# A four-layer graph network: GpSimd's indirect DMAs written out, with 128-row scatters, a byte mask and two gather buffers per group

## The chip, the core and the metric

One core of a Trainium2 chip runs the whole kernel. The metric is device time in microseconds, the median of three runs. Engines: PE (TensorE), DVE (VectorE), ACT (ScalarE), POOL (GpSimd) and SP (SyncE, which only issues DMAs here).

## The reference

100,000 nodes with 128 float32 features, 25,000 edges sorted by destination. Four layers follow each other, each with a residual and a layer norm:

```python
edge_index = jnp.stack([src, dst])
x = _layernorm(x + _L0_gnn_ref(x, L0_gnn_W, L0_gnn_b, src, dst, 100000), axis=-1)
x = _layernorm(x + _L1_gnn_ref(edge_index, x), axis=-1)
x = _layernorm(x + _L2_gnn_ref(x, W1, b1, W2, b2, W3, b3, edge_index), axis=-1)
x = _layernorm(x + _L3_gnn_ref(x, edge_attr_3, edge_weight, src, dst, 100000, ...), axis=-1)
```

Layer 0 is a mean over neighbours and one matrix (SAGE), layer 1 three unweighted propagations, layer 2 three GCN layers and one more propagation, layer 3 an equivariant message layer with a small network on the edge weights. All of them rest on one pattern: gather the source rows of the edges, and add them up by destination (`segment_sum`).

## The kernel before

Nodes without an incoming edge go through the layers by themselves. So the kernel computes every node as if it had none ("node rows", 100,000 of them), and separately the 25,000 rows of the edges' sources and destinations, where the sums matter. An edge table holds one row per edge; a table for each round lies in HBM.

**Tiling.** P = 125 rows fill the partitions, J = 4 such tiles are a group (C = 500 rows), two groups A and B (`b` = 0, 1) are a pair; 25 pairs cover the edges, 100 pairs the nodes. A stage named "preparation" first compares neighbouring destinations and writes `mask` (1 where a row goes on with the run of the row before), counts the runs, and finds for each edge's source the row in the edge table that holds that node's result (`slot_or_zero`, `slot_or_local`), or where the result goes in the output (`out_row`, N where it goes nowhere).

**Rounds.** Rounds 0 to 8 go over the 25 pairs of edges. Each gathers rows with indirect DMAs on POOL, PE transposes them to columns, DVE adds up runs with one scan of the mask and the values (L1498), PE transposes back, and ACT and DVE finish the rows, which SP stores to the next round's table. Rounds 0, 1, 2, 4, 5 and 6 carry node rows beside the edges; rounds 3 and 7 don't. Round 0 gathers 8 + 8 tiles a pair (source rows and destination rows straight from `x`), rounds 1 to 7 gather 8. Round 8 gathers 8, computes the messages, and scatters 8 result tiles a pair to the output. A round starts when the stores of the round before have landed.

**POOL's program** (L541 to L669). `gather` (L559) issues J indirect DMAs, one for each tile of 128 partitions: their destination `g_src_all[b]` or `g_dst_all[b]` has 128 partitions, of which PE reads 125. Since the rounds are loops (`pool.Fori`, two pairs a turn), the index columns of a pair are first copied to a fixed place, `iw` (`indices`, L566), by POOL itself; `iw` has two sides, so the copy for the next pair stands before group B's gathers. A group's gathers wait until PE has transposed that buffer's last content (`x_T`, `e_T` or `xg_T`, two groups before). In a loop such a wait compares a semaphore with a register (`wait_own`, L249). In round 8 `targets` (L645) copies eight columns of `out_row` to `ow` when the scatters before the last have landed, waits for that copy, and `scatter8` (L633) issues eight scatters of 125 rows out of `e_out`, each group's four after DVE has written it (`e_rdy`). Row numbers of N are dropped by the scatter's bounds check. The order in a turn is: gathers of pair k, targets and scatters of pair k - 2.

**Waiting on POOL.** PE's `edge_in`, `x_to_cols` (L728, L774) and in round 8 `gathered` (L932) wait for the landing counts `got_src[b]`, `got_dst[b]`. DVE's `result` (L1723) waits for the scatters of the pair before (`put_fin[b]`), since there is one `e_out` for each b.

Of the kernel before, what the change touches and what calls it, by code (L numbers as in the profile page):

```python
# [22 lines left out]
BF16 = mybir.dt.bfloat16  # L23
I32 = mybir.dt.int32
# [5 lines left out]
P = 125  # L30
J = 4
# [47 lines left out]
def gnn_kernel(nc, a, out):  # L79
    with ExitStack() as ctx:  # L80
# [23 lines left out]
        mask = sb("mask", [128, E], BF16)  # L104
# [3 lines left out]
        src_i = sb("src_i", [P, T], I32)  # L108
        dst_i = sb("dst_i", [P, T], I32)
# [36 lines left out]
        iw_all = pair_of("iw", [128, 4 * J], I32)  # L146
        iw = [t[0:P] for t in iw_all]
        g_src_all = pair_of("g_src", [128, J, D])
        g_dst_all = pair_of("g_dst", [128, J, D])
        g_src = [t[0:P] for t in g_src_all]  # L150
        g_dst = [t[0:P] for t in g_dst_all]
# [23 lines left out]
        self_in = [g_dst, loc[1], loc[2]]  # L175
# [10 lines left out]
        e_out = pair_of("e_out", [P, J, D])  # L186

        work = pair_of("work", [128, 5, 512])
        ow = pair_of("ow", [P, 2 * J], I32)
# [27 lines left out]
        def flat(t):  # L217
# [7 lines left out]
            "u_step z_step z_step2 u_step2 ow_rdy rad_one u_var u_std u_scl x_out_rdy loc1_ps loc1_sb loc2_ps loc2_sb v_rdy "  # L225
# [3 lines left out]
            "xg_T xg_sb up_ps msg msg_step mid_T mid_sb1 mid_sb2 msgo_ps run_T idx"  # L229
        ).split()}  # L230
        got_src = pair_sem("got_src")
        got_dst = pair_sem("got_dst")
# [126 lines left out]
        def _(sp):  # L359
# [3 lines left out]

            setup(src_i[:, :], a["src_pt"])
# [177 lines left out]
        def _(pool):  # L542
            pool.memset(ident[:, :], 0.0).then_inc(s["setup_pool"], 1)
# [7 lines left out]
            for t in iw_all:  # L551
                pool.memset(t[:, :], 0).then_inc(s["setup_pool"], 1)
            pool.wait_ge(s["setup_pool"], 6)
# [12 lines left out]
            def indices(r, k, q):  # L566

                index = src_i if r == 0 else slot_or_zero if r < 4 else slot_or_local
                pair = bass.ds(k * 2 * J, 2 * J)
                pool.tensor_copy(iw[q][:, 0:2 * J], index[:, pair]).then_inc(s["idx"], 1)  # L570
                if r == 0:
                    pool.tensor_copy(iw[q][:, 2 * J:4 * J], dst_i[:, pair]).then_inc(s["idx"], 1)

            def indices_there(r, k):
                wait_own(pool, s["idx"], 2 * (k + 1) if r == 0 else (r + 1) * PAIRS + k + 1)

            def body(r, k, q, more=True):


                G = 2 * (r * PAIRS + k)  # L580
                indices_there(r, k)
                for b in range(2):

                    def from_src():
                        gather(g_src_all[b], a["x"] if r == 0 else table[r - 1], iw_all[q][:, b * J:(b + 1) * J],
                               got_src[b])
# [4 lines left out]
                    wait(pool, "e_T", G + b - 2, sep=True)  # L591
                    if b and more:
                        indices(r, k + 1, 1 - q)
                    if r == 0:
                        gather(g_dst_all[b], a["x"], iw_all[q][:, (2 + b) * J:(3 + b) * J], got_dst[b])
                    else:
                        from_src()

            for r in range(ROUNDS - 1):
# [4 lines left out]
                indices(r, 0, 0)  # L604
                if r:
# [9 lines left out]
                body(r, PAIRS - 2, 1)  # L615
                body(r, PAIRS - 1, 0, more=False)
# [3 lines left out]
            indices(8, 0, 0)  # L620
# [4 lines left out]
            def gather8(k, q, more=True):  # L625
                indices_there(8, k)
                for b in range(2):
                    wait(pool, "xg_T", 2 * k + b - 2, sep=True)
                    if b and more:
                        indices(8, k + 1, 1 - q)  # L630
                    gather(g_src_all[b], table[7], iw_all[q][:, b * J:(b + 1) * J], got_src[b])

            def scatter8(k, q):  # L633

                wait_own(pool, s["ow_rdy"], k + 1)
# [9 lines left out]
            def targets(k, q):  # L645
                for b in range(2):
                    wait_dma(pool, put_fin[b], k - 1, 16 * J, sep=True)
# [1136 lines left out]
```

## Time and profile before

| | us |
|---|---|
| median of 3 runs (4206.62 to 4208.88) | 4208.48 |
| the profiled execution | 4204.47 |
| its span, first to last instruction | 4202.7 |
| PE, DVE, ACT, POOL busy in it | 3025.0, 3180.7, 2329.7, 2345.9 |

The mean granted clock of PE is 0.786 of full speed. In the span of 4202.7 us the preparation takes the first 304 us (to the first scan of round 0), and the nine rounds follow one another. Busy times are sums over stages in which different engines are full, so they are to be read round by round. POOL counts as busy while it makes the descriptors of an indirect DMA; what it says as "issue" is idle time of the engine in which no semaphore was being waited for. An indirect DMA's busy time is not its transfer: the rows land after it.

### The profile page before, as it was taken

Reading aid. Unit: us, or ns where it says so; the run is one execution under the profiler, and the core shown is the slowest. Engines: PE = TensorE matmul, PEld = TensorE weight load, DVE = VectorE, ACT = ScalarE, POOL = GpSimd, SP = SyncE. Lnnn points to the kernel's source line nnn. Section 1 sums busy time; section 2 is a strip of 40 time slices with the busy share of each in tenths; the row PEclk is TensorE's granted clock in tenths of the full one; section 3 lists DMA queues with packets and bytes.
Section 4 is the critical chain, followed back from the end, with each engine's and each line's share of the span. In section 5 each row is a group of like instructions: output and inputs, shape, how many; then the busy total and the mean of one; then the engine's idle time right before and its main releaser. Section 6 shows DMA issues by size and latency. Waiting matters only on the chain. (4 is left out here: it accounts for less than half of the span.)

```text
span 4202.7 us, 82094 instructions
## 1 busy us (share of the span) xinstructions
PE 3025.0 (72%) x16150; PEld 2283.9 (54%) x16150; DVE 3180.7 (76%) x10386; ACT 2329.7 (55%) x5908; POOL 2345.9 (56%) x2486
## 2 busy tenths in 40 slices
PE   5988878778878872222788878888998555566664
PEld 5986666656656652122566656664554555344443
DVE  7888888879989986878788878883333888656555
ACT  0007777767767774445798979894444566211111
POOL 2017777656656655554555455544554655577777
PEclk8559999999999995555999999995555555667776
DMA  4426666676667668876565556554444788333332
GB/s 96 91 64 178 184 187 185 184 161 149 147 129 150 148 138 149 163 163 145 145 163 154 152 146 164 153 152 114 122 121 118 198 212 212 104 83 87 82 84 68
DMA packets 803472, 592.96 MB, mean 141 GB/s; under 512 B 96806, under 2 KB 718283, under 8 KB 803404
## 3 DMA queue, kind: packets, MB, share of 16 engines
q1 hardware_dynamic: 723404, 449.52, 38.6%
q0 software_dynamic: 80000, 142.72, 18.6%
q8 instruction: 20, 0.33, 0.0%
q14 instruction: 48, 0.39, 0.0%
HBM read 342.79 MB, written 250.40 MB: 141 GB/s over the span
## 5 line engine op out<-in xcount | busy, mean ns | idle before, releaser
L561 POOL DMA_INDIRECT g_src<-table,iw x1600 | 1618.0, 1011 | 1053.0 <-issue 479.5
L1498 DVE TENSOR_TENSOR_SCAN run<-mask,run,ps_e 128x500 f32<-128x500 f32 (+1 forms) x275 | 344.0, 1251 | 139.2 <-PE ps_e L679 114.0
L684 PE MATMUL ps_r<-ident,run 128*125 128x128 f32 x600 | 127.3, 345 | 435.1 <-DVE run L1498 432.5
L986 ACT ACTIVATE x_out<-v_sb,u_nb,u_rs 125x128 f32<-125x128 f32 x1000 | 411.5, 494 | 0.0
L561 POOL DMA_INDIRECT g_src<-in_x_dram,iw x200 | 211.3, 1057 | 315.0 <-PE ps_xT L679 255.3
L679 PE MATMUL ps_e<-ident,g_src 125*128 125x125 f32 x1300 | 243.6, 320 | 184.7 <-DMA g_src<-table,iw 184.7
L684 PEld LDWEIGHTS ps_r<-ident,run 128*125 128x125 f32 x600 | 97.4, 231 | 498.4 <-DVE run L1498 386.8
L679 PEld LDWEIGHTS ps_e<-ident,g_src 125*128 125x128 f32 x1300 | 181.2, 167 | 305.7 <-issue 179.7
L812 PE MATMUL ps_h<-x2T,w_gcn 128*128 128x500 f32 x500 | 265.3, 613 | 57.1 <-ACT x2T L986 42.6
L640 POOL DMA_INDIRECT out_dram<-e_out,ow x200 | 241.9, 1209 | 96.5 <-issue 86.5
L690 PEld LDWEIGHTS ps_h<-w_gcn,h2T 128*125 128x125 f32 x2000 | 255.0, 192 | 66.1 <-issue 63.2
L1447 DVE BATCH_NORM_STATS2 z_st<-z_sb 125x6 f32<-125x128 f32 x1000 | 217.2, 280 | 73.0 <-ACT z_sb L986 73.0
L690 PE MATMUL ps_h<-w_gcn,h2T 128*125 128x128 f32 x2000 | 269.1, 279 | 0.8 <-issue 0.8
L690 PE MATMUL ps_z<-w_sage_self,xT 128*125 128x128 f32 x2000 | 261.0, 273 | 11.4 <-ACT xT L986 11.4
L823 PE MATMUL ps_h<-h1T,w_gcn 128*128 128x500 f32 x500 | 254.5, 590 | 11.2 <-ACT h1T L986 10.4
L690 PEld LDWEIGHTS ps_z<-w_sage_self,xT 128*125 128x125 f32 x2000 | 241.0, 188 | 22.9 <-ACT xT L986 11.8
L986 ACT ACTIVATE e<-ps_e,col_dv 125x128 f32<-125x128 f32 x500 | 142.4, 371 | 181.2 <-PE ps_e L690 181.1
L561 POOL DMA_INDIRECT g_dst<-in_x_dram,iw x200 | 207.6, 1038 | 57.7 <-issue 53.5
L986 ACT ACTIVATE xdT<-ps_e 128x500 f32<-128x500 f32 x100 | 58.3, 583 | 311.2 <-PE ps_e L679 311.2
L1566 DVE TENSOR_TENSOR e<-e,b_row 125x512 f32<-125x512 f32 x150 | 100.5, 670 | 164.3 <-ACT e L986 164.3
L1447 DVE BATCH_NORM_STATS2 u_st<-v_sb 125x6 f32<-125x128 f32 x1000 | 218.1, 281 | 8.5
L690 PEld LDWEIGHTS ps_e<-w_gcn,xdT 128*125 128x125 f32 x1000 | 138.2, 213 | 158.5 <-DVE xdT L1505 158.5
(250 smaller groups left out, 8101.5 us busy)
## 6 DMA issues: line engine op xcount, KB each, us to landing
table<-e_out SPq DMA_DIRECT2D x400, 224.0 KB
g_dst<-table SPq DMA_DIRECT2D x300, 224.0 KB
x_in<-in_x_dram SPq DMA_DIRECT2D x200, 224.0 KB
out_dram<-x_out SPq DMA_DIRECT2D x200, 224.0 KB
table<-loc SPq DMA_DIRECT2D x150, 224.0 KB
loc<-table SPq DMA_DIRECT2D x150, 224.0 KB
g_src<-table,iw POOLq DMA_INDIRECT x1600
work<-in_dst_ext_dram SPq DMA_DIRECT2D x50, 250.5 KB
```

The source lines that it names most:

```text
L561: pool.indirect_dma_start(out=dst[:, j, :], out_offset=None, in_=src, in_offset=bass.IndirectOffsetOnAxis(ap=index[:, j:j + 1], axis=0)).t ...
L640: pool.indirect_dma_start(out=out, out_offset=bass.IndirectOffsetOnAxis(ap=ow[q][:, i:i + 1], axis=0), in_=e_out[b][:, j, :], in_offset=No ...
L679: i = nc.tensor.transpose(ps[bank][:, j * P:(j + 1) * P], src(j), ident[0:P, 0:P])
L684: i = nc.tensor.transpose(rows(bank)[:, j, :], src[:, j * P:(j + 1) * P], ident[:, :])
L690: i = mm(rows(bank)[:, j, :], lhs[:, j * P:(j + 1) * P], w, start=(j == 0 if bias is not None else True), stop=bias is None, skip_group_ch ...
L812: mm(ps["h1"][:, 0:C], w_gcn[0][:, :], x2T[b][:, :], start=True, stop=True).then_inc(s["h1_ps"], 1)
L823: mm(ps["h2"][:, 0:C], w_gcn[1][:, :], h1T[b][:, :], start=True, stop=True).then_inc(s["h2_ps"], 1)
L986: return nc.scalar.activation(out_, in_, func, bias=bias, scale=scale)
L1447: q.inc(v.bn_stats(sts[:, j, :], x[:, j, :]))
L1498: v.tensor_tensor_scan(run[b][:, :], mask[:, bass.ds(g * C, C)], xT[b][:, :] if r == 0 else ps[e_bank(r, b)][:, 0:C], run[1 - b][:, C - 1: ...
L1566: v.tensor_tensor(e2[b][:, :, :], e1[b][:, :, :], b4(b_row[r - 3][0:P, :]), ALU.add).then_inc(s["e_biased"], 1)
```

## The change

Five things change.

1. The index columns live in tiles of 128 partitions (`index_of`), whose last rows are set ahead of loading: 0 for gathers, N for the scatter target. Gathers and scatters read a column of them directly; `iw`, `ow`, `indices`, `targets` and their semaphores go. Seven memsets on POOL fill those rows and those of `e_out`, and SP's first load waits for them.
2. POOL's rounds are written out for all pairs: no loops, and every wait compares with a constant.
3. Each group has two gather buffers, used by even and odd pairs (`q`), with a landing semaphore for each; a group's gathers wait for the transpose four groups before, not two. Round 8 uses the first one alone and waits as before.
4. A scatter takes 128 rows of `e_out_all` instead of 125.
5. `mask` has one byte an element instead of two, which makes room for the buffers.

```diff
-        mask = sb("mask", [128, E], BF16)
+        mask = sb("mask", [128, E], U8)
...
-        slot_or_zero = sb("slot_or_zero", [P, T], I32)
-        slot_or_local = sb("slot_or_local", [P, T], I32)
-        out_row = sb("out_row", [P, T], I32)
+        index_of = {n: sb(f"index_{n}", [128, T], I32)
+                    for n in ("src", "dst", "slot_or_zero", "slot_or_local", "out_row")}
+        src_i, dst_i, slot_or_zero, slot_or_local, out_row = (t[0:P, :] for t in index_of.values())
...
-        g_src_all = pair_of("g_src", [128, J, D])
-        g_dst_all = pair_of("g_dst", [128, J, D])
+        g_src_all = [pair_of(f"g_src{b}", [128, J, D]) for b in range(2)]
+        g_dst_all = [pair_of(f"g_dst{b}", [128, J, D]) for b in range(2)]
...
-        e_out = pair_of("e_out", [P, J, D])
+        e_out_all = pair_of("e_out", [128, J, D])
+        e_out = [t[0:P] for t in e_out_all]
...
+        def landed(eng, sm, r, k, q):
+
+            uses = ((PAIRS + 1 - q) // 2) * r
+            eng.wait_ge(sm[q], (k - q) * (8 * J) + 16 * J * (uses + 1))
...
+            sp.wait_ge(s["pads"], 7)
             setup(src_i[:, :], a["src_pt"])
...
+            for n, t in index_of.items():
+                pool.memset(t[96:128, :], N if n == "out_row" else 0).then_inc(s["pads"], 1)
+            for t in e_out_all:
+                pool.memset(t[96:128, :, :], 0.0).then_inc(s["pads"], 1)
+            pool.wait_ge(s["pads"], 7)
...
-            def indices(r, k, q):
...
-            def body(r, k, q, more=True):
-
+            def column(index, g):
+                return index_of[index][:, g * J:(g + 1) * J]
+
+            def body(r, k):
 
                 G = 2 * (r * PAIRS + k)
-                indices_there(r, k)
+                q = k % 2
+                index = "src" if r == 0 else "slot_or_zero" if r < 4 else "slot_or_local"
                 for b in range(2):
...
+                    g = 2 * k + b
                     if r == 0:
-                        wait(pool, "x_T", G + b - 2, sep=True)
...
+                        wait(pool, "x_T", G + b - 4)
+                        gather(g_src_all[b][q], a["x"], column(index, g), got_src[b][q])
+                        wait(pool, "e_T", G + b - 4)
+                        gather(g_dst_all[b][q], a["x"], column("dst", g), got_dst[b][q])
                     else:
-                        from_src()
+                        wait(pool, "e_T", G + b - 4)
+                        gather(g_src_all[b][q], table[r - 1], column(index, g), got_src[b][q])
...
-                body(r, 0, 0)
-                with pool.Fori(0, (PAIRS - 3) // 2) as step:
-                    for i in (1, 2):
-                        body(r, step * 2 + i, i % 2)
...
+                for k in range(PAIRS):
+                    body(r, k)
...
+            def gather8(k):
                 for b in range(2):
...
+                    wait(pool, "xg_T", 2 * k + b - 2)
+                    gather(g_src_all[b][0], table[7], column("slot_or_local", 2 * k + b), got_src[b][0])
+
+            def scatter8(k):
+
                 for b in range(2):
-                    wait(pool, "e_rdy", 2 * (8 * PAIRS + k) + b, sep=True)
+                    wait(pool, "e_rdy", 2 * (8 * PAIRS + k) + b)
+                    target = column("out_row", 2 * k + b)
                     for j in range(J):
-                        i = b * J + j
                         pool.indirect_dma_start(
-                            out=out, out_offset=bass.IndirectOffsetOnAxis(ap=ow[q][:, i:i + 1], axis=0),
-                            in_=e_out[b][:, j, :], in_offset=None, bounds_check=N - 1,
+                            out=out, out_offset=bass.IndirectOffsetOnAxis(ap=target[:, j:j + 1], axis=0),
+                            in_=e_out_all[b][:, j, :], in_offset=None, bounds_check=N - 1,
                             oob_is_err=False).then_inc(put_fin[b], 16)
...
+            for k in range(PAIRS):
+                gather8(k)
+                if k >= 2:
+                    scatter8(k - 2)
             for k in (PAIRS - 2, PAIRS - 1):
-                targets(k, k % 2)
-                scatter8(k, k % 2)
+                scatter8(k)
...
-                        wait_dma(pe, got_dst[b], k + 1, 16 * J)
-                        to_cols("e", lambda j: g_dst[b][:, j, :]).then_inc(s["e_T"], 1)
+                        landed(pe, got_dst[b], r, k, q)
+                        to_cols("e", lambda j: g_dst[b][q][:, j, :]).then_inc(s["e_T"], 1)
```

On POOL, in the loop of round 0, one pair stands like this before (the rows in brackets name the semaphores waited for; `cols` stands for a wait on a register):

```order
L561 DMA g_src<-in_x_dram,iw 128x128 [waits x_T,cols]
L561 DMA g_src<-in_x_dram,iw 128x128 x3
L561 DMA g_dst<-in_x_dram,iw 128x128 [waits e_T,cols]
L561 DMA g_dst<-in_x_dram,iw 128x128 x3
L561 DMA g_src<-in_x_dram,iw 128x128 [waits x_T,cols]
L561 DMA g_src<-in_x_dram,iw 128x128 x3
L570 ISA [waits e_T,cols]
L570 COPY iw<-src_i 125x8
L572 REGISTER_ALU
L572 COPY iw<-dst_i 125x8
L561 DMA g_dst<-in_x_dram,iw 128x128 x4
```

The changed program has the same pair without copies and register steps; the waits name the same semaphores, two groups further back, and the number in a name is the group's. On POOL, round 0, one pair written out:

```order
L567 DMA g_src_0<-in_x_dram,index_src 128x128 [waits x_T]
L567 DMA g_src_0<-in_x_dram,index_src 128x128 x3
L567 DMA g_dst_0<-in_x_dram,index_dst 128x128 [waits e_T]
L567 DMA g_dst_0<-in_x_dram,index_dst 128x128 x3
L567 DMA g_src_1<-in_x_dram,index_src 128x128 [waits x_T]
```

The first two pairs of it, 32 gathers instead of 16, stand ahead of the first such wait. On POOL, in the loop of round 8, one pair's step before (`put_fin` counts landed scatters):

```order
L561 DMA g_src<-table,iw 128x128 [waits xg_T,cols]
L561 DMA g_src<-table,iw 128x128 x3
L570 ISA [waits xg_T,cols]
L570 COPY iw<-slot_or_local 125x8
L561 DMA g_src<-table,iw 128x128 x4
L255 REGISTER_ALU
L648 ISA [waits cols,put_fin_1,put_fin_0]
L648 COPY ow<-out_row 125x8
L255 ISA [waits ow_rdy,cols]
L640 DMA out_dram<-e_out,ow 100000x128 [waits e_rdy,cols]
L640 DMA out_dram<-e_out,ow 100000x128 x3
```

And on POOL, round 8, the same step in the changed program:

```order
L567 DMA g_src_0<-table,index_slot_or_local 128x128 [waits xg_T]
L567 DMA g_src_0<-table,index_slot_or_local 128x128 x3
L621 DMA out_dram<-e_out,index_out_row 100000x128 [waits e_rdy]
L621 DMA out_dram<-e_out,index_out_row 100000x128 x3
L621 DMA out_dram<-e_out,index_out_row 100000x128 [waits e_rdy]
```

The copies of `iw` and `ow` are gone, and with them POOL's wait for its own copy (`ow_rdy`) and for landed scatters (`put_fin`); what is left to wait for is PE's transpose and DVE's result.

## Rows read from the trace of the kernel before

**Rows 1.** Windows by round (0, 1, 4, 6, 8): us, busy by engine, PEclk, DMA.

```profile
core 0: us, PE busy (x) PEld busy (x) DVE busy (x) ACT busy (x) POOL busy (x), PEclk, DMA share, GB/s
304.40:847.30 542.90, 430.34 (x2887) 340.49 (x2887) 436.43 (x1712) 388.05 (x967) 406.89 (x423) 0.98 0.65 181
847.30:1212.50 365.20, 301.61 (x1916) 229.09 (x1916) 327.63 (x1200) 265.49 (x604) 212.68 (x225) 0.98 0.68 148
...
2001.40:2420.90 419.50, 353.77 (x2300) 266.22 (x2300) 364.36 (x1250) 365.21 (x1000) 213.89 (x225) 0.98 0.56 154
...
2840.10:3243.70 403.60, 382.45 (x1039) 198.69 (x1039) 140.66 (x190) 189.77 (x531) 195.27 (x225) 0.52 0.44 117
...
3594.40:4202.70 608.30, 364.98 (x1400) 264.01 (x1400) 353.84 (x1150) 92.06 (x200) 443.48 (x449) 0.71 0.30 83
```

**Rows 2.** Groups of POOL, 308.5 to 827 us: busy us, mean ns | idle before, releasers.

```profile
L561 POOL DMA_INDIRECT g_src<-in_x_dram,iw x188 | 199.6, 1062 | 62.7 <-issue 55.8 <-PE ps_xT L679 6.3 <-PE ps_e L679 0.6
L561 POOL DMA_INDIRECT g_dst<-in_x_dram,iw x188 | 193.9, 1031 | 54.1 <-issue 50.2 <-POOL iw L572 3.1 <-PE ps_xT L679 0.9
```

**Rows 3.** Timeline of POOL, round 0: start us, us, instruction [idle before <-releaser].

```profile
308.54 0.94 POOL L561 DMA_INDIRECT g_src<-in_x_dram,iw  x1 [5.72 <-PE ps_xT L679]
...
825.62 0.94 POOL L561 DMA_INDIRECT g_dst<-in_x_dram,iw  x1 [0.30 <-issue]
```

**Rows 4.** Groups of POOL, 3594 to 4157.5 us (round 8 to its last gather).

```profile
L640 POOL DMA_INDIRECT out_dram<-e_out,ow x176 | 213.2, 1211 | 85.6 <-issue 77.9 <-DMA out_dram<-e_out,ow 6.7 <-POOL ow L648 1.0
L561 POOL DMA_INDIRECT g_src<-table,iw x200 | 191.9, 960 | 86.8 <-issue 80.1 <-PE ps_e L679 6.1 <-DVE e_out L1457 0.6
```

**Rows 5.** Timeline of PE, one pair of round 8.

```profile
3772.82 0.65 PE L679 MATMUL ps_e<-ident,g_src 125*128 125x125 f32 x4 [1.26 <-DMA g_src<-table,iw]
...
3777.82 1.07 PE L679 MATMUL ps_e<-ident,g_src 125*128 125x125 f32 x4 [2.46 <-DMA g_src<-table,iw]
...
3796.13 0.65 PE L679 MATMUL ps_e<-ident,g_src 125*128 125x125 f32 x4 [2.64 <-DMA g_src<-table,iw]
```

**Rows 6.** Timeline of POOL, an index copy in round 0.

```profile
512.09 0.39 POOL L570 COPY iw<-src_i 125x8 int32 x1
...
512.77 0.97 POOL L561 DMA_INDIRECT g_dst<-in_x_dram,iw  x1 [0.15 <-POOL iw L572]
```

**Rows 7.** Timeline of DVE, the first scans of pairs 2 and 4 in round 0.

```profile
339.09 1.23 DVE L1498 TENSOR_TENSOR_SCAN run<-mask,run,xT 128x500 f32<-128x500 bf16 x1
...
378.61 1.33 DVE L1498 TENSOR_TENSOR_SCAN run<-mask,run,xT 128x500 f32<-128x500 f32 x1
```

**Rows 8.** Timeline of POOL and DVE, the end of round 8.

```profile
4156.14 0.94 POOL L561 DMA_INDIRECT g_src<-table,iw  x1 [0.30 <-issue]
...
4196.10 1.19 POOL L640 DMA_INDIRECT out_dram<-e_out,ow  x1 [0.30 <-issue]
...
4170.54 1.27 DVE L1457 TENSOR_SCALAR e_out<-e,e_mv,e_rs 125x128 f32<-125x128 f32 x4
...
4181.11 1.11 DVE L1457 TENSOR_SCALAR e_out<-e,e_mv,e_rs 125x128 f32<-125x128 f32 x4
```

**Rows 9.** DMA queues (packets, MB, share), 3755.79 to 3766.3 and 500 to 540 us.

```profile
q0 software_dynamic: 560, 0.40, 16.3%
...
q0 software_dynamic: 903, 1.86, 17.5%
```

**Rows 10.** Timeline of POOL at the start.

```profile
0.76 0.20 POOL L543 MEMSET ident<- 128x128 f32 x1 [0.29 <-POOLq L1773]
...
19.29 0.44 POOL L570 COPY iw<-src_i 125x8 int32<-125x8 int32 x1 [17.14 <-DMA mb<-in_mlp_b_dram]
```

**Rows 11.** Waits of POOL, 3594 to 4157.5 us: us in total, times, longest.

```profile
POOL out_dram L640 <- issue: 77.9, 153, 3.2
```

**Rows 12.** One line's instructions (ns min/median/max), and a group of DVE.

```profile
L1498 DVE TENSOR_TENSOR_SCAN run<-mask,run,ps_e x275: 1221/1254/1257, 856.5 to 3574.0; 128x500 f32<-128x500 f32 x129, 128x500 f32<-128x500 bf16 x9
...
L1498 DVE TENSOR_TENSOR_SCAN run<-mask,run,xT x50: 1227/1259/1330, 304.4 to 829.3; 128x500 f32<-128x500 f32 x44, 128x500 f32<-128x500 bf16 x6
...
L1354 DVE TENSOR_TENSOR mask<-work 128x500 int32 x48 | 32.6, 679 | 15.9 <-DVE col_j L1386 14.4 <-DMA work<-in_src_dram 1.5
```

More of the change, by code:

```diff
@@ L23 @@
 BF16 = mybir.dt.bfloat16
+U8 = mybir.dt.uint8
 I32 = mybir.dt.int32
@@ L144, in gnn_kernel @@
         eps_col = sb("eps_col", [128, 3])
-        iw_all = pair_of("iw", [128, 4 * J], I32)
-        iw = [t[0:P] for t in iw_all]
-        g_src_all = pair_of("g_src", [128, J, D])
-        g_dst_all = pair_of("g_dst", [128, J, D])
-        g_src = [t[0:P] for t in g_src_all]
-        g_dst = [t[0:P] for t in g_dst_all]
+        g_src_all = [pair_of(f"g_src{b}", [128, J, D]) for b in range(2)]
+        g_dst_all = [pair_of(f"g_dst{b}", [128, J, D]) for b in range(2)]
+        g_src = [[t[0:P] for t in ts] for ts in g_src_all]
+        g_dst = [[t[0:P] for t in ts] for ts in g_dst_all]
         x_in = pair_of("x_in", [P, J, D])
@@ L174, in gnn_kernel @@
         run_self = xdT
-        self_in = [g_dst, loc[1], loc[2]]
+        self_in = [[g_dst[b][0] for b in range(2)], loc[1], loc[2]]
         e1 = pair_of("e1", [P, J, D])
@@ L228, in gnn_kernel @@
             "rad_sq rad_x rad_exp rad_rdy m1_ps m1_sb m2_ps m2_sb m3_ps m3_sb "
-            "xg_T xg_sb up_ps msg msg_step mid_T mid_sb1 mid_sb2 msgo_ps run_T idx"
+            "xg_T xg_sb up_ps msg msg_step mid_T mid_sb1 mid_sb2 msgo_ps run_T pads"
         ).split()}
-        got_src = pair_sem("got_src")
-        got_dst = pair_sem("got_dst")
+        got_src = [pair_sem(f"got_src{b}") for b in range(2)]
+        got_dst = [pair_sem(f"got_dst{b}") for b in range(2)]
         got_x = pair_sem("got_x")
@@ L550, in _ @@
                       allow_small_or_imprecise_dtypes=True).then_inc(s["setup_pool"], 1)
-            for t in iw_all:
-                pool.memset(t[:, :], 0).then_inc(s["setup_pool"], 1)
-            pool.wait_ge(s["setup_pool"], 6)
+            pool.wait_ge(s["setup_pool"], 4)
             pool.affine_select(out=ident[:, :], in_=ident[:, :], compare_op=ALU.not_equal, fill=1.0,
@@ L603, in _ @@
                     pool.wait_ge(s["setup_out"], 7 * 16)
-                indices(r, 0, 0)
-                if r:
                     for b in range(2):
@@ L623, in _ @@
                 pool.wait_ge(put_x[b], LOAD * (PAIRS + NODE_PAIRS))
-            def gather8(k, q, more=True):
-                indices_there(8, k)
+            def gather8(k):
                 for b in range(2):
[L628 to L635, printed above, removed]
+                    wait(pool, "xg_T", 2 * k + b - 2)
+                    gather(g_src_all[b][0], table[7], column("slot_or_local", 2 * k + b), got_src[b][0])
@@ L643, in scatter8 @@
                             oob_is_err=False).then_inc(put_fin[b], 16)
-            def targets(k, q):
-                for b in range(2):
-                    wait_dma(pool, put_fin[b], k - 1, 16 * J, sep=True)
-                pool.tensor_copy(ow[q][:, :], out_row[:, bass.ds(k * 2 * J, 2 * J)]).then_inc(s["ow_rdy"], 1)
-            gather8(0, 0)
-            targets(0, 0)
-            gather8(1, 1)
-            gather8(2, 0)
-            scatter8(0, 0)
-            def step8(k, q, more=True):
-                gather8(k, q, more)
-                targets(k - 2, q)
-                scatter8(k - 2, q)
@@ L660, in _ @@
-            with pool.Fori(0, (PAIRS - 5) // 2) as step:
-                for i in (3, 4):
-                    step8(step * 2 + i, i % 2)
-            step8(PAIRS - 2, 1)
-            step8(PAIRS - 1, 0, more=False)
+            for k in range(PAIRS):
+                gather8(k)
+                if k >= 2:
+                    scatter8(k - 2)
             for k in (PAIRS - 2, PAIRS - 1):
-                targets(k, k % 2)
-                scatter8(k, k % 2)
+                scatter8(k)
             for b in range(2):
@@ L698, in _ @@
             last_first = {3: 6 * PAIRS - 1, 6: 2 * (PAIRS + NODE_PAIRS) - 1}
-            pe.wait_ge(s["setup_pool"], 7)
+            pe.wait_ge(s["setup_pool"], 5)
             pe.wait_ge(s["cols"], 1)
@@ L726, in body @@
                 K = r * PAIRS + k
+                q = (k if isinstance(k, int) else part.like) % 2
                 def edge_in(b):
@@ L745, in edge_in @@
                         wait(pe, "scan", G - before)
-                    wait_dma(pe, got_src[b], K + 1, 16 * J)
-                    to_cols(e_bank(r, b), lambda j: g_src[b][:, j, :]).then_inc(s["e_T"], 1)
+                    landed(pe, got_src[b], r, k, q)
+                    to_cols(e_bank(r, b), lambda j: g_src[b][q][:, j, :]).then_inc(s["e_T"], 1)
                     if r in (4, 5, 6):
@@ L781, in x_to_cols @@
                     if r == 0:
-                        wait_dma(pe, got_src[b], k + 1, 16 * J)
-                        to_cols("xT", lambda j: g_src[b][:, j, :]).then_inc(s["x_T"], 1)
+                        landed(pe, got_src[b], r, k, q)
+                        to_cols("xT", lambda j: g_src[b][q][:, j, :]).then_inc(s["x_T"], 1)
                     else:
@@ L1286, in _ @@
             dve.wait_ge(s["setup_in"], n_setup_in[0])
-            dve.wait_ge(s["setup_pool"], 7)
+            dve.wait_ge(s["setup_pool"], 5)
+            dve.wait_ge(s["pads"], 7)
             st.inc(v.tensor_copy(tf[:, :, :, :], dst_tile[:, :, :, :]))
```

28 lines of the change are left out of this document (3 added, 25 removed).

## The prediction

> **What bounds the kernel now.** I read first the busy time of each engine round by round [rows 1]: the nine rounds have different limits, so a share of the whole span says little. Look in that view for the engine that fills its stretch. In round 1 DVE is busy 327.6 of 365.2 us, in round 4 ACT and DVE 365.2 and 364.4 of 419.5, in round 6 PE 382.5 of 403.6; GpSimd (POOL) has 200 gathers in each and is busy 195 to 214 us. Only rounds 0 and 8 have 400 indirect DMAs, and there POOL is high: 406.9 of 542.9 us and 443.5 of 608.3.
>
> Then POOL's own groups in those two rounds. Look at the idle time before them: in round 0 the 376 gathers from 308.54 us on are busy 199.6 + 193.9 us and idle 62.7 + 54.1 us before, nearly all of it "issue" [rows 2], the gap of 0.30 us that stands between any two [rows 3]. So nothing keeps POOL waiting: it issues back to back, 376 gathers in 825.62 + 0.94 - 308.54 = 518.0 us [rows 3], 22.04 us for a pair's 16. Round 0 runs at POOL's rate, though POOL shows as 75% busy. Round 8 is the same: 176 scatters and 200 gathers up to the last gather, idle 85.6 + 86.8 us, again issue but for 6.1 us on PE [rows 4]. PE in turn waits for what POOL brings, twice in a pair: 2.46 and 2.64 us in the one shown [rows 5].
>
> **The change part by part.** All sums are against the profiled execution, 4204.47 us (span 4202.7); the median, 4208.48, lies 4.0 above it.
>
> *Second gather buffer, round 0.* POOL may now be four groups ahead instead of two. Before the wait at 308.54 us it has issued 24 gathers of round 0; now it will have issued 40, for 16 more go out while the mask is still being prepared and POOL would rest. The wait that ends at 308.54 is for the same transpose as before. So 360 gathers are left instead of 376. *Index copies, round 0:* at the copies the next gather starts 0.68 us after the last one ended (512.09 to 512.77 [rows 6]), elsewhere 0.30: 0.38 us a pair less, 22.04 - 0.38 = 21.66. Then 360 / 16 x 21.66 = 487.4 us against 518.0: **-30.6 us**. That holds only if PE, ACT and DVE can do a pair faster than POOL. Rows from before POOL became the limit say yes: the scans of pairs 2 and 4 start at 339.09 and 378.61 [rows 7], 19.8 us a pair. At that rate the consumers, who begin a pair (22 us) further behind POOL, catch up after 22 / (21.66 - 19.8), some 12 pairs, well before the 25th.
>
> *Second buffer, rounds 1 to 7.* DVE, ACT or PE fill these rounds [rows 1], and each round's start waits for the stores of the round before, which the change leaves; a gather that is there sooner waits longer. I take 0; ends 0 and -10 us.
>
> *Copies and register waits, round 8.* From 3594.44 (its first gather) to 4157.08 (end of the last [rows 8]) pass 562.6 us. The 376 DMAs are busy 213.2 + 191.9 = 405.1 us [rows 4]; the plain gap before each makes 376 x 0.305 = 114.7; the wait on PE stays, 6.1 less two gaps, 5.5: 525.3. The other **37.3 us** are the index copies and the stall after each target copy, where the sequencer waits for the copy and then has to start up again before the first scatter. With constants and no copies both go. What could be late next is DVE's result: it is ready 14.7 us after the gather that it needs has been issued [rows 8], and its scatter comes 20.4 us after that gather (below), so it is in time.
>
> *128-row scatters.* A scatter takes 1211 ns, a gather of 128 rows 960 ns beside it [rows 4], though the scatter has three rows fewer. The DMA view shows what differs: 560 packets for the 7 scatters from 3755.79 to 3766.3 us, 80 each, but 903 for 29 gathers from 500 to 540 us, 31 each [rows 9]. The uneven row count seems to be cut in more pieces. No row shows a 128-row scatter; its price lies between the gather's 960 and 1211 x 128/125 = 1240 ns. I take 980, near the gather, since the shape is then the gather's and only the bounds check is left over. 176 x (1.211 - 0.980) = **-40.7 us** up to the last gather.
>
> The Trainium skill (DMA: Bandwidth & Descriptors, section "Anatomy of one DMA — SWDGE (gpsimd) path") calls descriptor generation small, with many descriptors made before their cost shows, and the rest a fixed cost. By that rule the row count changes nothing for POOL, the term is 0, and the sum is the second rival's; the trace disagrees so far, as 128 rows take 960 ns and 125 take 1211.
>
> A pair in round 8 is then 8 x (0.960 + 0.305) + 8 x (0.980 + 0.305) = 20.4 us of POOL. Can the consumers follow? PE's pair runs from 3772.82 to 3796.13, 23.3 us, with 2.46 + 2.64 of waits for gathers [rows 5]: 18.2 without. It is a mixture of both clocks: the same four transposes take 0.65 us and 1.07. Were all of it at the lower clock, I estimate from that ratio 2.8 us more, 21.0. POOL stays the limit in the likelier case.
>
> *The end.* After the last gather come three pairs of scatters. The results of the last two pairs are ready at 4170.54 + 1.27 and 4181.11 + 1.11 [rows 8], 14.7 and 25.1 us after the last gather's end. With 10.3 us for a pair's scatters the second pair starts at 14.7, the third at 25.1 and ends 35.4 us after it or a little later; now that is 4196.10 + 1.19 - 4157.08 = 40.2. **-4 us**.
>
> *Pads.* SyncE's first load now waits for seven POOL memsets, and setup, which ends at 19.29 [rows 10], shifts with it. A 128-column memset takes 0.20 us; five of 200 columns at some 0.25 and two of 512 at some 0.55 make **+2.3** (0.7 to 3.2). DVE and POOL wait for the loads, so it is on the path.
>
> *Program written out.* POOL's list grows from 361 to 1110 rows and must be fetched. Cover: the sequencer runs ahead of the engine. If 10 more fetches each stopped POOL for as long as its longest issue stall in round 8, 3.2 us [rows 11], a third of them in rounds 0 and 8, that were +11; I take 0.
>
> *One-byte mask.* The compare that writes it is in the preparation; 500 scans read it. The scan's median is 1254 ns with its other operand in PSUM and 1259 in SBUF [rows 12], so where it reads does not set its rate; I take 0.
>
> Sum: 2.3 - 30.6 - 37.3 - 40.7 - 4 = -110.3, so 4094.2 for a profiled execution and **4098 us** for the median.
>
> **Rivals.**
> - *Forecast*: 4098, by itself 4082 to 4115. Chance 0.56.
> - *The scatter does not get cheaper* (its bounds check, not its row count, is what costs): 40.7 + 3.6 us less gain, 4142. For: only scatters have a bounds check. Against: the packets. Chance 0.20.
> - *The consumers become the bound*: PE at the lower clock in round 8 (25 x 0.6 = 15 us lost) and 21.0 us a pair in round 0 (another 12): 4125. Against: 19.8 and 18.2 above. Chance 0.14.
> - *Slower than before*: the scan reads one-byte elements at a worse rate. In rounds 1, 2, 4 and 5 DVE is nearly full, 200 scans on the path; it decides from 110 / 200 = 0.55 us a scan. If converting costs what another pass over 128x500 does, the compare's 679 ns [rows 12], 200 x 0.68 = 136 us: 4234. For: no row has a one-byte operand. Against: one rate for two operand places. Chance 0.06.
> - The rest, 0.04: several of the small ends at once, the gain eaten up.
>
> **How the numbers follow.** 4098 is the first case. 4080 to 4150 takes in the first three (0.90, a little less at their edges): below, the gather's own 960 ns and -10 us in rounds 1 to 7; above, the second rival with some fetching. 0.2% of this time is 8.4 us, about what a measurement can tell from no change; the first three cases are faster by far more: faster 0.90, same 0.04 (the rest), slower 0.06.
>
> **What would show it.** Round 0 shorter by 30 us, POOL's gathers back to back and the last one near 798; round 8 some 82 us shorter, with scatters near 980 ns and about 31 packets, and no gap over 0.4 us before a pair's first scatter; rounds 1 to 7 within 5 us; scans at 1.25 us. Scatters of 1.2 us make the second rival right; POOL waiting for PE in round 0, or for DVE ahead of scatters, the third; longer scans the fourth.

## The result, and the profile after

The changed kernel takes **4143.18 us** (median of 4 runs, 4140.6 to 4144.15) against 4208.15 before: a ratio of 0.9845, interval 0.9828 to 0.9862. It is 65 us faster where 110 were forecast. The time lies in the range, but the 45 us that are missing went at a place where the prediction had put nothing.

Round by round, with boundaries as in [rows 1] (a round begins with its first gather; round 0 with its first scan). The windows of the changed kernel, rounds 0 to 4, 6 and 8:

```profile
306.50:818.00 511.50, 423.27 (x2887) 338.81 (x2887) 434.00 (x1712) 384.20 (x967) 376.22 (x360) 0.98 0.71 190
818.00:1198.70 380.70, 304.02 (x1916) 230.98 (x1916) 328.23 (x1200) 265.37 (x604) 194.21 (x200) 0.96 0.63 142
1198.70:1574.90 376.20, 304.60 (x1887) 231.36 (x1887) 325.86 (x1190) 263.05 (x598) 194.47 (x200) 0.95 0.64 137
1574.90:2018.70 443.80, 105.44 (x413) 87.07 (x413) 331.04 (x910) 197.02 (x402) 214.26 (x200) 0.52 0.82 149
2018.70:2438.30 419.60, 352.79 (x2300) 266.32 (x2300) 363.87 (x1250) 365.14 (x1000) 200.82 (x200) 0.98 0.56 154
...
2857.40:3260.20 402.80, 379.97 (x1039) 196.21 (x1039) 140.57 (x190) 189.72 (x531) 189.44 (x200) 0.53 0.43 117
...
3609.90:4142.40 532.50, 339.67 (x1400) 251.05 (x1400) 353.68 (x1150) 91.96 (x200) 388.54 (x400) 0.74 0.33 94
```

The same view of the kernel before, rounds 2 and 3, which [rows 1] leaves out:

```profile
1212.50:1574.00 361.50, 298.05 (x1887) 226.10 (x1887) 324.84 (x1190) 262.48 (x598) 212.55 (x225) 0.98 0.68 143
1574.00:2001.40 427.40, 109.39 (x413) 85.34 (x413) 331.50 (x910) 197.13 (x402) 222.48 (x225) 0.52 0.78 154
```

Round 0 is 31.4 us shorter (542.9 to 511.5), round 8 75.8 (608.3 to 532.5). Rounds 4 to 7 lose or gain 1 us or less each. But rounds 1, 2 and 3 are **15.5, 14.7 and 16.4 us longer**, 46.6 together, with the busy time of DVE, PE and ACT nearly as it was (DVE 327.63 and 328.23 in round 1). Setup takes 2.1 us more (first scan at 304.4, now 306.5). The sum, 2.1 - 31.4 + 46.6 - 1.8 - 75.8, is the 60.3 us by which the profiled span got shorter (4202.7 to 4142.4).

Where a round gets longer and its engines do the same work, look for who waits. ACT's waits in round 1 of the changed kernel (us in total, times, longest), then one row of its timeline:

```profile
ACT z_sd L951 <- DVE z_mv L1416: 50.0, 48, 1.3
ACT loc L951 <- DMA table<-loc: 17.9, 1, 17.9
```

```profile
863.34 0.60 ACT L951 ACTIVATE loc<-ps_h 125x512 f32<-125x512 f32 x1 [17.86 <-DMA table<-loc]
```

It is one single wait, for a store of `loc` to land so that the buffer can be written again; before, the same wait was 2.6 us in all. DVE stands still for 17.6 us behind it, 37 us after the round's first scan, and from the next pair on the round runs as before. So the store was late at the start of the round. In the 40 us from the first scan on, the DMA queues (packets, MB, share of the 16 engines) were, before (856.5 to 896.5 us):

```profile
q1 hardware_dynamic: 10264, 5.86, 48.9%
q0 software_dynamic: 695, 1.42, 43.0%
```

and in the changed kernel (827.3 to 867.3 us):

```profile
q0 software_dynamic: 726, 1.46, 60.7%
q1 hardware_dynamic: 6755, 3.77, 33.0%
```

q0 carries POOL's gathers, q1 SP's loads and stores. The gathers take more of the engines' time, and SP's bytes fall from 5.86 to 3.77 MB. What makes gathers so dear in these rounds is seen when the share of q0 is set beside its packets, for a whole round. The kernel before, round 1 (365.2 us) and round 4 (419.5 us):

```profile
q1 hardware_dynamic: 48640, 40.98, 36.4%
q0 software_dynamic: 6400, 13.12, 31.2%
...
q1 hardware_dynamic: 68300, 51.22, 43.5%
q0 software_dynamic: 6400, 13.12, 12.6%
```

The same 6400 packets and 13.12 MB hold the engines 2.2 times as long: 0.312 x 16 x 365.2 / 6400 = 285 ns a packet in round 1, 0.126 x 16 x 419.5 / 6400 = 132 ns in round 4. What differs is which rows they read. In rounds 1 to 3 the index is `slot_or_zero`: 19,508 of the 25,000 sources (counted in the reference's inputs) have no incoming edge, and all of those read one and the same row of zeros, row E of the table. From round 4 on they read their own rows. This view of the kernel before was there to be read, and the prediction used it only for packet counts.

Round 8 behaved as forecast. Groups of POOL, 3609 to 4098 us (to the last gather's end), beside [rows 4]:

```profile
L567 POOL DMA_INDIRECT g_src<-table,index_slot_or_local x200 | 191.8, 959 | 107.6 <-issue 59.7 <-DMA table<-e_out 41.9 <-PE ps_e L643 5.4
L621 POOL DMA_INDIRECT out_dram<-e_out,index_out_row x177 | 174.3, 985 | 57.1 <-issue 53.6 <-DVE e_out L1423 3.5
```

A scatter takes 985 ns instead of 1211. Issue is 53.6 us for 177, the plain 0.30 each: no stall is left in front of a pair's first scatter.

### The profile page after: what moved, and what is told of

Same layout as the page of the kernel before. It is cut to its first block, busy times and chain, and to the rows that moved or that the text cites. A ratio compares the mean times of both kernels' runs of the same rounds, so it can differ in the third digit from the quotient of the medians.

```text
span 4142.4 us, 80158 instructions
## 1 busy us (share of the span) xinstructions
PE 2997.7 (72%) x16150; PEld 2281.1 (55%) x16150; DVE 3179.5 (77%) x10386; ACT 2325.2 (56%) x5908; POOL 2207.3 (53%) x2216
## 4 chain that ended last, share of the span: by engine, by line
DVE 26%; PE 18%; issue 17%; POOL 16%; ACT 13%; DMA 5%; SPq 3%; DVEq 1%; ACTq 1%; POOLq 0%
POOL g_src L567 8%; POOL g_dst L567 4%; DVE run L1464 4%; POOL out_dram L621 4%; ACT x_out L951 3%; ACT e_out L951 3%; DVE z_st L1413 3%; PE ps_e L654 3%; DMA work<-in_edge_weight_dram 2%; SPq L292 2%; PE ps_h L829 2%; PE ps_h L677 2%; DVE u_st L1413 2%; DVE v_sb L1508 2%; PE ps_e L677 2%
## 5 line engine op out<-in xcount | busy, mean ns | idle before, releaser
L567 POOL DMA_INDIRECT g_src<-table,index_slot_or_local x1000 | 982.8, 983 | 917.0 <-issue 438.3
L567 POOL DMA_INDIRECT g_src<-table,index_slot_or_zero x600 | 602.9, 1005 | 568.8 <-PE ps_e L643 326.6
L567 POOL DMA_INDIRECT g_src<-in_x_dram,index_src x200 | 211.6, 1058 | 309.2 <-PE ps_xT L643 231.6
L567 POOL DMA_INDIRECT g_dst<-in_x_dram,index_dst x200 | 209.8, 1049 | 61.0 <-issue 60.7
L621 POOL DMA_INDIRECT out_dram<-e_out,index_out_row x200 | 196.8, 984 | 68.5 <-issue 59.7
```

Of the source, the lines that this page charges most:

```text
L567: pool.indirect_dma_start(out=dst[:, j, :], out_offset=None, in_=src, in_offset=bass.IndirectOffsetOnAxis(ap=index[:, j:j + 1], axis=0)).t ...
L621: pool.indirect_dma_start(out=out, out_offset=bass.IndirectOffsetOnAxis(ap=target[:, j:j + 1], axis=0), in_=e_out_all[b][:, j, :], in_offs ...
```

## The experiments

One theory of the lost 46 us, and two rivals. **A**: the gathers of rounds 1 to 3 all read one row, which holds the DMA engines long; with four groups ahead, 16 gathers instead of 8 are let out at the start of a round, and SP's transfers stand behind them. **Rivals**: B, the mere number of gathers ahead does it, whichever rows they read; C, another part of the change does it.

### Two groups ahead in rounds 1 to 3

```diff
-                        wait(pool, "e_T", G + b - 4)
+                        wait(pool, "e_T", G + b - (2 if r < 4 else 4))
                         gather(g_src_all[b][q], table[r - 1], column(index, g), got_src[b][q])
```

> The changed kernel, but in rounds 1 to 3 the gathers of a group wait for the transpose two groups before, as in the kernel before, and not four. Theory A (in these rounds 78% of the gathered rows are one and the same zero row of the table; packets of gathers take 279 to 383 ns on average there against 125 to 134 ns in rounds 4 to 7; with 16 more of them let out when the round starts, SP's loads and stores stand behind them): the 15.5, 14.8 and 15.3 us that rounds 1, 2 and 3 lost come back, 4143.2 - 45.6 = 4097.6 us, and ACT no longer waits 17.9 us for the store of loc near the start of round 1. Rival C (what cost them is another part, the missing index copies or the written-out waits): nothing moves, 4143 us.

Measured: **4100.69 us**, ratio to the kernel before 0.9749 (0.9733 to 0.9766). Rounds 1 to 3 are back:

```profile
817.50:1182.60 365.10, 301.75 (x1916) 229.19 (x1916) 328.45 (x1200) 265.51 (x604) 194.53 (x200) 0.98 0.65 149
1182.60:1544.50 361.90, 298.06 (x1887) 226.24 (x1887) 325.64 (x1190) 262.50 (x598) 194.10 (x200) 0.98 0.61 143
1544.50:1976.00 431.50, 105.87 (x413) 86.71 (x413) 331.33 (x910) 197.13 (x402) 216.62 (x200) 0.53 0.81 153
```

365.1, 361.9 and 431.5 us against 365.2, 361.5 and 427.4 before, and ACT waits 2.2 us for a store of `loc` in round 1, not 17.9. C falls: copies, constants, mask and pads are all as in the changed kernel. That the gathers run four groups ahead costs some 42 us. A and B are not told apart yet.

### The zero row spread over 125 rows, four groups ahead

```diff
-        table = [dram(f"table{r}", (E + 1 if r < 3 else 2 * E, D)) for r in range(8)]
+        table = [dram(f"table{r}", (E + P if r < 3 else 2 * E, D)) for r in range(8)]
-        zero_row = sb("zero_row", [1, D])
+        zero_row = sb("zero_row", [P, D])
-                sp.dma_start(table[r][E:E + 1, :], zero_row[:, :]).then_inc(s["setup_out"], 16)
+                sp.dma_start(table[r][E:E + P, :], zero_row[:, :]).then_inc(s["setup_out"], 16)
-            st.inc(v.tensor_scalar(col["c7"][:, :], col["j1"][:, :], float(-E), None, ALU.add))
+            st.inc(v.tensor_scalar(col["c7"][:, :], col["j1"][:, :], col["own"][:, 0:1], None, ALU.subtract))
...
-            st.inc(v.tensor_scalar(col["c7"][:, :], col["c7"][:, :], float(E), None, ALU.add))
+            st.inc(v.tensor_scalar(col["c7"][:, :], col["c7"][:, :], col["own"][:, 0:1], None, ALU.add))
```

(`own` in column 0 holds E + p for partition p.)

> The changed kernel with four groups ahead kept, but 125 zero rows behind each of the first three tables instead of one: partition p gathers row E + p where it gathered row E. Theory A (one row that everybody reads): packets of gathers fall to 125 to 135 ns in rounds 1 to 3, the losses of rounds 1 and 2 (15.5 and 14.8 us) go, and round 3, where DVE waits for loads of edge weights, gets back its 15.3 and perhaps part of the 76 us by which it is longer than round 7 did before: 4098 us or less, down to some 4020. Rival B (the mere number of gathers in front of SP's transfers costs, whichever rows they read): packets may get shorter, but the stalls at the starts of the rounds stay, 4143 us.

Measured: **4061.82 us**, ratio 0.9654 (0.9636 to 0.9672). Rounds 1 to 3; q0 over round 1; and both queues in the 40 us from the first scan of round 1 on (819.2 to 859.2 us):

```profile
811.20:1176.40 365.20, 303.81 (x1916) 231.25 (x1916) 328.45 (x1200) 265.62 (x604) 195.65 (x200) 0.98 0.52 149
1176.40:1537.60 361.20, 298.73 (x1887) 226.76 (x1887) 325.49 (x1190) 262.50 (x598) 197.77 (x201) 0.98 0.50 143
1537.60:1931.10 393.50, 104.72 (x413) 86.43 (x413) 331.56 (x910) 196.79 (x402) 217.40 (x200) 0.54 0.67 168
```

```profile
q1 hardware_dynamic: 48640, 40.98, 37.1%
q0 software_dynamic: 6400, 13.12, 14.7%
...
q1 hardware_dynamic: 10284, 5.89, 52.9%
q0 software_dynamic: 969, 1.98, 19.0%
```

A packet now takes 0.147 x 16 x 365.2 / 6400 = 134 ns, against 132 in round 4 of the kernel before. At the start of the round SP moves 5.89 MB again, while POOL's gathers move more than in either kernel (1.98 MB). The stalls at the starts are gone although POOL runs four groups ahead as in the changed kernel, so B falls. Round 3 drops below what it was before, 427.4 to 393.5: DVE's wait for loads of edge weights shrinks from 42.8 us before (55.4 in the changed kernel) to 10.1.

### The same spread in the kernel before, and with two groups ahead

The same edit on the kernel before:

> The kernel before with nothing changed but 125 zero rows behind the first three tables. Theory A (a row that everybody reads costs the DMA engines, and whoever stands behind those reads): with two groups ahead rounds 1 and 2 were full with DVE's work and stay as they are, 347 and 344 us; round 3, where DVE waited 42.8 us for loads of edge weights, gets 30 to 40 us shorter: 4209 - 30 to 40 = 4169 to 4179 us. If only the depth of four groups brought the stalls in and the hot row costs nothing at two, 4209 us.

Measured: 4165.63 us, ratio 0.9886 (0.9869 to 0.9902). Round 3 takes 388.5 us instead of 427.4, and DVE's wait for edge weights is 7.3 us; the scans of rounds 1 and 2 take 345.4 and 343.3 us, 1.7 and 0.4 less than before. So the one row cost the kernel before 38.9 us too, in round 3, the one round where it stood in DVE's way at a depth of two.

The same edit on the changed kernel, with two groups ahead in rounds 1 to 3:

> The changed kernel with the spread zero rows and two groups ahead in rounds 1 to 3. If four groups ahead do harm only by reading one row, and help nowhere outside round 0, this is the same as the run with spread zero rows and four ahead, 4062 us within 5, each of rounds 1 to 3 within 3 us of it. If the second buffer helps these rounds once the hot row is gone, it is slower by what it brought; if depth does harm by itself, faster.

Measured: 4062.7 us, ratio 0.9646 (0.9629 to 0.9662), the same as with four ahead; by the scans rounds 1 to 3 take 347.5, 343.8 and 365.8 us against 348.4, 344.6 and 364.6. Once the row is spread the depth makes no difference there. So the second buffer brings rounds 1 to 3 nothing, and rounds 4 to 7 moved by 1.8 us in all: that part of the prediction was right. That the buffer takes nothing was wrong.

### Two groups ahead everywhere

```diff
-                        wait(pool, "x_T", G + b - 4)
+                        wait(pool, "x_T", G + b - 2)
...
-                        wait(pool, "e_T", G + b - 4)
+                        wait(pool, "e_T", G + b - 2)
```

(the second line in both branches)

> The changed kernel with two groups ahead in all rounds. Rounds 1 to 3 as in the run with two groups ahead there (theory A: 45.6 us back). Round 0: if my sum for it is right, 16 gathers of it no longer go out during the preparation, 16 x 1.35 = 21.7 us more, while the missing copies keep their 9: in all 4143.2 - 45.6 + 21.7 = 4119 us. If round 0's gain came from the missing copies alone, round 0 stays as it is: 4098 us.

Measured: **4122.47 us**, ratio 0.9801 (0.9785 to 0.9817). Round 0, first scan to last: 513.3 us, against 494.5 in the changed kernel and 526.1 before. So the second buffer is worth 18.8 us of round 0, and the rest of the change there (no copies, no register steps) 12.8; forecast were 21.7 and 8.9. Each of the three is one execution; in others with four groups ahead round 0 took as little as 486.3 us (next section), by which the buffer's part would be 27.0.

### Scatters of 125 rows

```diff
-                            out=out, out_offset=bass.IndirectOffsetOnAxis(ap=target[:, j:j + 1], axis=0),
-                            in_=e_out_all[b][:, j, :], in_offset=None, bounds_check=N - 1,
+                            out=out, out_offset=bass.IndirectOffsetOnAxis(ap=target[0:P, j:j + 1], axis=0),
+                            in_=e_out[b][:, j, :], in_offset=None, bounds_check=N - 1,
```

> The changed kernel with scatters of 125 rows, as before. If the row count is what made a scatter cheaper: 1.21 us instead of 0.984, 80 packets instead of about 31, and 200 x 0.227 = 45 us at most, 40 of them before the last gather: 4183 to 4189 us. If something else made it cheaper (the target index read from its own column, the missing copy): scatters stay at 0.98 us and the time at 4143.

Measured: 4171.05 us, ratio 0.992 (0.9903 to 0.9936). Groups of POOL in round 8, to the last gather:

```profile
L621 POOL DMA_INDIRECT out_dram<-e_out,index_out_row x179 | 216.5, 1210 | 57.9 <-issue 54.3 <-DVE e_out L1423 3.6
```

1210 ns again. Round 8 takes 522.3 us by its scans, 38.9 more than the changed kernel's 483.4. The whole is only some 28 us longer, less than expected: in this profiled execution round 0 took 486.3 us, not 494.5. Nothing in the edit reaches round 0; over the runs shown here with four groups ahead there it lies between 486.3 and 494.5, with gathers of 1.023 to 1.045 us on average after the first 40 (this run, and the changed kernel). What makes that difference between runs was not found.

### Scatters of 128 rows, in the kernel before

The target copy `ow` and `e_out` get 128 partitions, whose last rows are set at the start, and the scatter reads all of them:

> The kernel before with nothing changed but scatters of 128 rows (the target copy and e_out get 128 partitions, their last rows are set at the start). If the row count alone is what a scatter costs: scatters at 0.98 us instead of 1.21 there too, 200 x 0.227 = 45 us of POOL in round 8, 40 of them before the last gather: 4208.2 - 40 to 45 = 4163 to 4168 us. If the count helps only together with the missing copies (the stall in front of a pair's first scatter takes up what is won): under 10 us less.

Measured: 4157.95 us, ratio 0.9875 (0.9858 to 0.9891); round 8 by its scans 511.3 us instead of 559.8. That is 48.5, more than the scatters themselves give (1211 to 999 ns, 42.4 us for 200): the stall in front of a pair's first scatter, which changed from pair to pair between 1.2 and 2.5 us before, is now a steady 1.07. Timeline of POOL at one pair:

```profile
3812.83 0.19 POOL L655 COPY ow<-out_row 125x8 int32 x1
3814.09 1.05 POOL L647 DMA_INDIRECT out_dram<-e_out,ow  x1 [1.07 <-issue]
```

### The target copy back

```diff
+                for b in range(2):
+                    if k > 1:
+                        pool.wait_ge(put_fin[b], (k - 1) * 16 * J)
+                pool.tensor_copy(ow[k % 2][:, :], index_of["out_row"][:, k * 2 * J:(k + 1) * 2 * J]
+                                 ).then_inc(s["ow_rdy"], 1)
+                pool.wait_ge(s["ow_rdy"], k + 1)
...
-                    target = column("out_row", 2 * k + b)
+                    target = ow[k % 2][:, b * J:(b + 1) * J]
```

> The changed kernel, in which round 8 again copies a pair's eight target columns on POOL, after the same wait for landed scatters, and waits for that copy before the scatters; all waits are with constants. My sum gave 37.3 us to the copies and stalls of round 8, of which the 23 copies of gather indices are 23 x 0.38 = 8.7. If the copy and the wait for it make the stall: 28 us back, 4143 + 28 = 4171. If the loop's register steps made most of it: the copy costs some 0.38 to 0.7 us a pair, 9 to 17 us, 4152 to 4160.

Measured: 4173.34 us, ratio 0.9916 (0.99 to 0.9933); round 8 by its scans 508.9 us, 25.5 more. Its groups of POOL over round 8:

```profile
L627 POOL DMA_INDIRECT out_dram<-e_out,ow x200 | 203.9, 1020 | 83.4 <-issue 53.6 <-POOL ow L620 18.4 <-DVE e_out L1429 7.2
L620 POOL COPY ow<-index_out_row 128x8 int32<-128x8 int32 x25 | 5.0, 200 | 0.1
```

The copies are 5.0 us. The waiting for them is 18.4, in 22 stalls of 0.84; as 0.30 of each is the plain gap, 11.8 of it is extra. The scatters, 1020 ns instead of 985, make some 7 more. So what the change saved here is more the stall that a copy on the same engine brings than the copy. The expectation had 28 us for this and 9 to 17 for the loop's register steps as the main cause; 25.5 speaks for the copy.

### Prices by row count and bounds check

Scatters of 128, 125, 124 and 112 rows in one group, and gathers of 128 (with a bounds check), 125, 124 and 128 rows, each on a line of its own:

```diff
+                    pool.indirect_dma_start(**take(0, 128, bounds_check=2 * E - 1, oob_is_err=False)).then_inc(got_src[b][0], 16)
+                    pool.indirect_dma_start(**take(1, 125)).then_inc(got_src[b][0], 16)
+                    pool.indirect_dma_start(**take(2, 124)).then_inc(got_src[b][0], 16)
+                    pool.indirect_dma_start(**take(3, 128)).then_inc(got_src[b][0], 16)
...
+                    pool.indirect_dma_start(**put(0, 128)).then_inc(put_fin[b], 16)
+                    pool.indirect_dma_start(**put(1, 125)).then_inc(put_fin[b], 16)
+                    pool.indirect_dma_start(**put(2, 124)).then_inc(put_fin[b], 16)
+                    pool.indirect_dma_start(**put(3, 112)).then_inc(put_fin[b], 16)
```

> A price list out of the changed kernel: in round 8 a group's four gathers have 128 rows with a bounds check, 125, 124 and 128 rows, and its four scatters 128, 125, 124 and 112 rows (the rows behind 125, 124 and 112 are left out, so that some results are not gathered or stored). If the row count decides (125 is cut in more pieces): the 125-row gather takes some 1.18 us, as the 125-row scatter its 1.21; 112 rows, seven times 16, cost no more than 128; 124 tells whether evenness is enough. If the bounds check decides: the checked 128-row gather takes 1.2 us, and all scatters the same. The bounds check by itself should be 0.03 us, the difference of a 128-row scatter (0.972) and a gather (0.944).

The kernel leaves out the results of some rows, so only its prices count, from one execution. The lines' instructions, ns min/median/max (L618 to L621 the gathers, L632 to L635 the scatters):

```profile
L618 POOL DMA_INDIRECT g_src<-table,index_slot_or_local x50: 1012/1023/1133, 3615.0 to 4158.3; - x50
...
L619 POOL DMA_INDIRECT g_src<-table,index_slot_or_local x50: 1194/1208/1521, 3616.3 to 4159.6; - x50
...
L620 POOL DMA_INDIRECT g_src<-table,index_slot_or_local x50: 1306/1311/1573, 3617.9 to 4161.1; - x50
...
L621 POOL DMA_INDIRECT g_src<-table,index_slot_or_local x50: 952/958/976, 3619.5 to 4162.7; - x50
...
L632 POOL DMA_INDIRECT out_dram<-e_out,index_out_row x50: 989/1006/1383, 3654.5 to 4196.2; - x50
...
L633 POOL DMA_INDIRECT out_dram<-e_out,index_out_row x50: 1207/1216/1258, 3655.8 to 4197.5; - x50
...
L634 POOL DMA_INDIRECT out_dram<-e_out,index_out_row x50: 1312/1326/1342, 3657.4 to 4199.1; - x50
...
L635 POOL DMA_INDIRECT out_dram<-e_out,index_out_row x50: 947/949/1070, 3659.0 to 4200.7; - x50
```

Gather and scatter have one price list: 958 and 1006 ns for 128 rows, 1208 and 1216 for 125, 1311 and 1326 for 124; a scatter of 112 takes 949. Fewer rows cost more where the count divides badly, and an even count is no help. The 1023 of the gather with a bounds check is 65 ns above the plain one, of which some is its place: it is the first of its group, and in the changed kernel the first of four plain gathers takes 992 ns (median) in round 8, the others 944 to 947. So the bounds check costs 0.07 us at most; 1023 - 992 makes it some 0.03, an estimate.

The Trainium skill (DMA: Bandwidth & Descriptors, section "Why a DMA increments its semaphore by 16 and not by 1") has the number of DMA engines that a DMA uses taken as the largest count up to 16 that divides the size of the slowest dimension on both of its sides. With the rows as that dimension this gives, as an estimate, 16 engines for 128 and 112 rows, 5 for 125 and 4 for 124, or 8, 7, 25 and 31 rows for each engine. POOL's prices here rise with these four numbers; how many engines each of these DMAs used is not shown. The rule that the prediction took from the same page of the Trainium skill (section "Anatomy of one DMA — SWDGE (gpsimd) path"), that many descriptors are made before their cost shows, is not what these rows show: 958 ns against 1208.

### The byte mask alone

The kernel before with `mask` in U8:

> The kernel before with a mask of one byte an element and nothing else. As I costed it at nothing: scans stay at 1.25 us, the compare that writes it near 0.68 us, and the time at 4208 (4200 to 4216). If a scan of one-byte elements were slower, the rounds that DVE fills would show it: 200 scans times the difference.

Measured: 4209.94 us, ratio 1.0 (0.9991 to 1.001). Its scans:

```profile
L1499 DVE TENSOR_TENSOR_SCAN run<-mask,run,ps_e x275: 1220/1253/1257, 855.6 to 3577.5; 128x500 f32<-128x500 f32 x129, 128x500 f32<-128x500 uint8 x9
```

1253 ns against 1254 [rows 12]: the mask's bytes don't matter to the scan.

## Why the prediction was right, and where it was wrong

The time, 4143.18 us, lies in the range, but by luck and not for a reason that the prediction gave: the range was stretched to 4150 for the second rival, which at 4142 is close to the result, and the mechanism of that rival did not happen. Step by step:

- **Second buffer, rounds 1 to 7** ("I take 0; ends 0 and -10 us"): this is the step that failed. The term measured +44.8: rounds 1 to 3 lost 46.6 us, rounds 4 to 7 won 1.8. The prediction looked at who fills these rounds and concluded that a gather that comes sooner only waits longer. It did not ask what the gathers that go out sooner collide with. They share the DMA engines with SP's loads and stores, and in rounds 1 to 3 78% of the rows that they read are one row, at twice the time a packet. 42.5 of the 45 us between forecast and result came back when only the depth in these rounds was undone (4100.69 us, where 4098 was forecast).
- **Second buffer, round 0**: 40 gathers were out before the wait, which now ends at 310.11 us, and the other 360 took until 795.89: 485.8 us, forecast 487.4, against 518.0 for 376 [rows 3]. The sum came out within 2 us; its split between the buffer and the rest was 18.8 and 12.8, not 21.7 and 8.9, and the spread of round 0 given above is wider than that difference.
- **Copies and stalls, and 128-row scatters, round 8**: from the first gather to the end of the last 562.6 us became 487.6, 75.0 less; forecast were 37.3 + 40.7 = 78.0. A scatter takes 985 ns where 980 was forecast, and 32 packets (224 for seven) where about 31 were. By the scans, the rows undone alone cost 38.9 us; the copies, with 125 rows on either side, are 559.8 - 522.3 = 37.5. With 128 rows on either side they are 511.3 - 483.4 = 27.9, since the odd rows also lengthened the stall.
- **The end**: after the last gather 35.2 us to the last scatter's end instead of 40.2, so -5.0 where -4 was forecast. From there to the end of the program it takes 9.6 us instead of 5.4, which eats most of that. The difference is in POOL's `DRAIN` at the end of the program, 7.9 us instead of 3.0, which begins at 4134.2 us, when the last scatter has landed (4134.0). It takes 2.4 us in the run with scatters of 125 rows and 3.3 in the kernel before with 128; why it is longer here is open.
- **Pads** +2.1 us, forecast +2.3. **Program written out**: 0, as taken; in round 8 no issue gap in front of POOL's DMAs is over the plain 0.3 us. **Byte mask**: 0, as taken.
- **Rivals**: scatters did get cheaper, scans did not get slower, and the consumers did not become the bound: in rounds 0 and 8 POOL's idle time is issue but for a few waits at the ends.

So the start, round 0 and round 8 with its end came to 2.1 - 31.4 - 75.8 = -105.1 us where -110.3 was forecast, and the loss outside them was missed. A rival "more gathers ahead push SP's transfers back" was not among those listed. The share of q0 by round, 31 to 34% in rounds 1 to 3 against 13 to 14 in rounds 4 to 7 of the kernel before, would have pointed to it.

The kernel with spread zero rows, 4061.82 us, beats both kernels; depth, row count and constants are then all as in the change.

## What to carry to other kernels

When a buffer is added, price what goes out sooner as well as who is ready sooner: for each stage set the share of each DMA queue beside its packets, and look for stages where the same packets take longer. Where a table has a "nothing here" row, have several copies of it, since the row that most indices point to is paid for by every transfer on the engines. For indirect DMAs pad the rows to the full 128, and keep index copies off the engine that issues them.

## What was not expected of the hardware

- Reads of one row: 285 ns a packet against 132 for distinct rows, and 134 once the row has 125 copies. Why one row is slow was not tried.
- An indirect DMA's time on POOL is not in proportion to its rows, and in the four counts tried it goes with how the count divides: a gather of 124 rows takes 1.31 us, of 125 1.21, of 128 0.96, a scatter of 112 0.95.
- The stall after a copy on POOL depends on what surrounds it: 1.2 to 2.5 us in a loop with 125-row scatters, 1.07 with 128 rows, 0.84 without the loop.
